# Packing two tiles of a feed-forward stage on the 128 partitions, with a written order for its last groups

### What does this kernel compute?

```python
scores = jnp.einsum('bnesd,bntd->bnest', q, k) * d ** 0.5 + causal
att = jax.nn.softmax(scores, axis=-1)
qkv = jnp.einsum('bnest,bntd->bnesd', att, v)
...
gs = jax.nn.softmax(jnp.einsum('bnsf,nef->bnse', out, gate_w) + gate_b[None, :, None, :], axis=-1)
mixed = jnp.einsum('bnsed,bnse->bnsd', out.reshape(b, nh, s, ne, d), gs)
hn = layernorm(mixed + resid, ln_g, ln_b)
fx = f_n.reshape(b, s, nh, d)
pm = fx == 0
hx = jax.nn.relu(jnp.where(pm, 0.0, fx @ fc1_w.T + fc1_b))
hx = jnp.where(pm, 0.0, hx @ fc2_w.T + fc2_b)
hx = layernorm(hx + fx, fnorm_g, fnorm_b)
fout = hx.reshape(b, s, h)
fg = jax.nn.softmax(fout @ fgate_w.T, axis=-1)
return (fout.reshape(b, s, nh, d) * fg[..., None]).reshape(b, s, h)
```

### Which lines change?

The feed-forward groups take four tiles, six times, then three groups of three. Two tiles are turned at once onto all 128 partitions, and both weight matrices and the centring matrix stand twice on the diagonal of a block matrix. The second product's bias, before a row of its weights, is added by a ScalarE pass of its own. The tail tile moves from the 33rd to the 32nd place, and step 32 is the last of the loop. What is left of the last three groups follows in a list `DRAIN` of (group, slot) that every engine walks; the last two groups have storage and PSUM banks of their own, and drop the waits for reuse. The first quarter of the tail stack is sent as soon as each part is there and the rest in steps 1 to 3; the copies of `h1` are issued one step sooner and ahead of the later parts.

```diff
-GT = 3
-CGROUPS = TILES // GT
+GT = 4
+FULL, STEADY = 6, 7
+SIZES = (GT,) * FULL + (3, 3, 3)
+CGROUPS = len(SIZES)
+FIRST = tuple(sum(SIZES[:g]) for g in range(CGROUPS))
+TAIL_TILE = B - 1
 def slot_step(g, k):
-    return GT * g + GT + 2 + k
+    return FIRST[g] + SIZES[g] + 1 + k
+LAST_STEP = B
+DRAIN = ((7, 2), (6, 5), None, (5, 8), (7, 3), (8, 0), (6, 6), (8, 1), (8, 2), (7, 4), (7, 5), (8, 3), (6, 7), (7, 6),
+         (8, 4), (8, 5), (6, 8), (8, 6), (7, 7), (8, 7), (7, 8), (8, 8))
...
+        def reused(g):
+            return 0 < g < STEADY
...
             def c_turn1(g, s):
-                for t in range(GT):
-                    mm = pe.transpose(banks[6][0:D, t * P:(t + 1) * P], yn[:, t, :], ident)
+                for j in range(u.blocks):
+                    mm = pe.transpose(at_turn(g)[:, j * P:(j + 1) * P], u.yn2[:, 2 * j:2 * j + 2, :].rearrange("p t d -> p (t d)"), ident)
             def c_first(g, s):
-                pe.matmul(banks[5][0:D, 0:GT * P], w("fc1"), fxT, start=True, stop=True).then_inc(s_fc1, 1)
+                pe.matmul(at_hidden(g), c("fc1"), u.fxT, start=True, stop=True).then_inc(s_fc1, 1)
             def c_second(g, s):
-                pe.matmul(banks[6][0:D, 0:GT * P], fc2_sb[:], hT, start=True, stop=True).then_inc(s_fc2, 1)
+                pe.matmul(at_turn(g), c("fc2"), u.hT, start=True, stop=True).then_inc(s_fc2, 1)
             def c_center2(g, s):
-                for t in range(GT):
-                    mm = pe.matmul(banks[5][:, t * YC:(t + 1) * YC], y2T[:, t * P:(t + 1) * P], w2[:], start=True, stop=True)
+                for j in range(u.blocks):
+                    mm = pe.matmul(at_centre(g)[:, 2 * j * YC:2 * (j + 1) * YC], u.y2T[:, j * P:(j + 1) * P], c("w2"), start=True, stop=True)
...
+            def c_biased(g):
+                act.activation(u.zT, at_turn(g), ACT.Identity, bias=c("fc2_b")).then_inc(s_biased, 1)
...
             # tensor engine, step_b
+                if s == B:
+                    tail_scores(B - 1)
...
+                if s == B:
+                    turn_out(TAIL_TILE)
+                    weigh_b(B - 1)
...
+            for part in DRAIN:
+                if part is None:
+                    turn_out(B)
+                else:
+                    drain(*part)
...
             # sync engine, step_b
                 if s < B:
                     send_m(s)
+                if s < GROUPS:
+                    send_h1(s)
                 if BUFS <= s + 2 < B:
                     send_rest(s + 2)
-                if 1 <= s <= GROUPS:
-                    send_h1(s - 1)
...
             # gpsimd
-                if 1 <= s <= TAIL + NTOK:
-                    send_token(s - 1)
+                if 1 <= s <= PAIRS // 2:
+                    send_tail(2 * s - 2, later, s_tlater_in)
+                    send_tail(2 * s - 1, later, s_tlater_in)
+                elif PAIRS // 2 < s <= PAIRS // 2 + TAIL:
+                    send_token(s - PAIRS // 2 - 1)
+                    send_token(TAIL + s - PAIRS // 2 - 1)
...
+            soon, later = slice(0, DCOLS // 4), slice(DCOLS // 4, DCOLS)
+            pool.wait_ge(s_tsplit, M4.at(0, "high"))
+            send_tails(0)
+            pool.wait_ge(s_tsplit, M4.at(0, "mid"))
+            send_tails(1)
+            pool.tensor_tensor(duos(tparts[:, 2, :]), by_duo(trest[:]), duos(tparts[:, 1, :]), ALU.subtract).then_inc(s_tsplit, 1)
+            pool.wait_ge(s_tsplit, M4.at(0, "low"))
+            send_tails(2)
```

More of the change, by code:

```diff
@@ L53 @@
 P1 = 3
-RING = 9
+RING = 12
 OC = D + NH + NE * NH
@@ L329, in fusion_kernel, with __init__, own @@
[L329 to L336, removed]
+        class Unit:
+            def __init__(self, first, then, n, within=None):
+                self.n = n
+                self.blocks = (n + 1) // 2
+                self.whole = {} if within is None else within.whole
+                wide = self.blocks * P
+                def own(name, take, n, *shape):
+                    if within is None:
+                        self.whole[name] = take(P, n, *shape)
+                    return self.whole[name][:, 0:n]
+                self.y2T = own("y2T", first, wide)
+                self.yh = own("yh", first, n, YC)
+                self.ysq2 = own("ysq2", first, n, D)
+                self.fo = own("fo", first, n, D)
+                self.fo_g = own("fo_g", first, n, D)
+                self.fo_b = own("fo_b", first, n, D)
+                self.fo_h = own("fo_h", first, n, D)
+                self.res = own("res", then, n, D)
+                self.rden = own("rden", then, n * NE, NH)
+                self.pl = own("pl", then, n * NE, NE * NH)
+                self.lgh = own("lgh", then, n, 2, NE * NH)
+                self.lg = own("lg", then, n, NE * NH)
+                self.gm = own("gm", then, n, NH)
+                self.ginv = own("ginv", then, n, NH)
+                self.g2 = own("g2", then, n * NE * NH)
+                self.om = own("om", then, n * NE, D)
+                self.omh = own("omh", then, n, 2, D)
+                self.mixed = own("mixed", then, n, D)
+                self.y = own("y", then, n, D)
+                self.ysq = own("ysq", then, n, D)
+                self.yn2 = own("yn", then, 2 * self.blocks, D)
+                self.yn = self.yn2[:, 0:n]
+                self.var_1 = own("var_1", then, n * NH)
+                self.eps_1 = own("eps_1", then, n * NH)
+                self.rs_1 = own("rs_1", then, n * NH)
+                self.fxT = own("fxT", then, wide)
+                self.hT = own("hT", then, wide)
+                self.zT = own("zT", then, wide)
+                self.var_2 = own("var_2", then, n * NH)
+                self.eps_2 = own("eps_2", then, n * NH)
+                self.rs_2 = own("rs_2", then, n * NH)
+                self.hp = own("hp", then, n * NH, NH)
+                self.hg = own("hg", then, n, NH)
+                self.hm = own("hm", then, n)
+                self.hinv = own("hinv", then, n)
@@ L338, in fusion_kernel, with unit @@
+        below = Carve(arena, B * D)
+        late.take(P, B * D)
+        o_ring = late.take(P, RING, NE, OC)
+        steady = Unit(below.take, late.take, GT)
+        short = Unit(None, None, SIZES[FULL], steady)
+        ends = [Unit(late2.take, room.take, SIZES[STEADY + i]) for i, room in enumerate((late, late2))]
+        def unit(g):
+            return steady if g < FULL else short if g < STEADY else ends[g - STEADY]
+        def reused(g):
+            return 0 < g < STEADY
         banks = [ctx.enter_context(nc.psum_tensor(f"bank{i}", [P, 512], F32)) for i in range(8)]
@@ L460, in c_at, with wide, at_turn, at_hidden @@
         def c_at(s, k):
-            g, left = divmod(s - slot_step(0, k), GT)
-            return g if left == 0 and 0 <= g < CGROUPS else None
+            if s > LAST_STEP:
+                return None
+            found = [g for g in range(CGROUPS - 1) if slot_step(g, k) == s]
+            return found[0] if found else None
+        def wide(g):
+            return unit(g).blocks * P
+        def at_turn(g):
+            return banks[6 if g < STEADY else 2 + g - STEADY][:, 0:wide(g)]
+        def at_hidden(g):
+            return banks[5][:, 0:wide(g)] if g < STEADY else banks[2 + g - STEADY][:, wide(g):2 * wide(g)]
+        def at_centre(g):
+            return banks[5 if g < STEADY else 2 + g - STEADY][:, 0:2 * unit(g).blocks * YC]
+        def place(i):
+            return {TAIL_TILE: B, B: TAIL_TILE}.get(i, i)
+        def h1_of(g):
+            return h1c[:, FIRST[g]:FIRST[g] + SIZES[g], :]
         def tiles_of(g):
-            return o_ring[:, GT * g % RING:GT * g % RING + GT]
+            at = FIRST[g] % RING
+            return o_ring[:, at:at + SIZES[g]]
         def duos(v):
@@ L474, in duo_at @@
         def duo_at(s):
-            return (s - 3) // DUO if s >= 3 and s % DUO == 1 and s - 2 < B else None
+            if s == B:
+                return LAST_DUO
+            return (s - 3) // DUO if 3 <= s < B and s % DUO == 1 else None
         def rounds(b):
@@ L524, in send_out @@
                 sp.wait_ge(s_v8, V8.at(g, "res"))
-                first = g * GT
-                n = min(GT, B - first)
+                first, n, res = FIRST[g], SIZES[g], unit(g).res
+                n = min(n, B - first)
                 sp.dma_start(out[first:first + n, 0:MAIN, :].rearrange("b t d -> t b d"), res[:, 0:n, :]).then_inc(s_c_out, 16)
-                if n < GT:
+                if g == TAIL_GROUP:
                     sp.dma_start(out[:, MAIN:S, :], res[:, n, :]).then_inc(s_c_out, 16)
@@ L548, in _ @@
                 step_b(s)
+            for part in DRAIN:
+                if part is not None and part[1] == 8:
+                    send_out(part[0])
             sp.wait_ge(s_c_out, 16 * (CGROUPS + 1))
@@ L619, in nonzero, with deviation1, deviation2 @@
```

(132 more changed lines are left out.)

242 lines of the change are left out of this document (123 added, 119 removed).

### What did one profiled run look like?

The page is one execution under the profiler, slowest core; times in us unless marked ns, Lnnn a source line. Parts: engine busy times, 40 slices in busy tenths (PEclk is TensorE's granted clock), DMA queues, the critical chain, the costliest instruction groups (busy, mean ns, idle before and its releaser), DMA issues. The chain is left out here.

```text
span 442.7 us, 8668 instructions
## 1 busy us (share of the span) xinstructions
PE 365.2 (82%) x2876; PEld 219.3 (50%) x2876; DVE 296.3 (67%) x800; ACT 197.9 (45%) x529; POOL 157.4 (36%) x211
## 2 busy tenths in 40 slices
PE   1678998685979889999799998999988999886441
PEld 1556776562545445565454564554545545434110
DVE  4836876252635826877758879488795887956733
ACT  1333675313544534465435464364553655452110
POOL 4520324216222140244333333352523525143253
PEclk9868999657997968999979999699998999996555
DMA  9510001216222222222222222122222222100000
GB/s 184 145 67 2 2 1 37 61 39 103 51 67 66 73 69 65 72 63 57 54 50 62 60 66 56 45 59 55 64 59 58 56 61 58 26 11 10 0 9 18
DMA packets 59626, 23.94 MB, mean 54 GB/s; under 512 B 33182, under 2 KB 58974, under 8 KB 59582
## 3 DMA queue, kind: packets, MB, share of 16 engines
q1 hardware_dynamic: 56304, 19.92, 19.4%
q10 hardware_dynamic: 2654, 2.39, 2.0%
q0 software_dynamic: 624, 1.08, 1.1%
HBM read 4.39 MB, written 1.08 MB: 12 GB/s over the span
## 5 line engine op out<-in xcount | busy, mean ns | idle before, releaser
L1210 DVE TENSOR_REDUCE mx<-bank 128x4 f32<-128x512 f32 (+1 forms) x96 | 64.2, 684 | 46.1 <-PE bank L1663 46.1
L869 ACT ACTIVATE o_flat<-bank 128x512 f32<-128x512 f32 x128 | 74.2, 588 | 26.6 <-PE bank L1677 25.6
L592 POOL TENSOR_TENSOR parts<-rest,parts 128x388 bf16<-128x388 f32 x32 | 30.0, 938 | 120.2 <-ACT parts L795 120.1
L1676 PE MATMUL bank<-masks_sb 128*128 128x512 bf16 x128 | 50.5, 394 | 8.7 <-DMA qstack<-mpartsT 7.4
L627 POOL TENSOR_TENSOR arena<-arena,half_neg 128x12 f32<-128x12 f32 x22 | 50.5, 2293 | 1.7
L1677 PE MATMUL bank<-qstack,kstack 99*128 99x512 bf16 x128 | 50.4, 394 | 0.0
L1659 PE MATMUL bank<-masks_sb 128*128 128x512 bf16 x96 | 41.1, 428 | 7.7 <-DVE mx L1210 6.7
L791 ACT ACTIVATE parts<-bank 128x388 bf16<-128x388 f32 x32 | 15.8, 493 | 67.6 <-PE bank L1543 67.6
L1663 PEld LDWEIGHTS bank<-kstack,qstack 96*128 96x128 bf16 x512 | 34.3, 106 | 15.8 <-issue 6.1
L1663 PE MATMUL bank<-kstack,qstack 96*128 96x128 bf16 (+1 forms) x512 | 41.9, 219 | 0.0
L1690 PE MATMUL bank<-o_flat,va 128*32 128x512 f32 x256 | 38.0, 669 | 0.4 <-ACT o_flat L869 0.4
(11 more groups left out here) (247 smaller groups left out, 706.1 us busy)
## 6 DMA issues: line engine op xcount, KB each, us to landing
qstack<-parts SPq DMA_DIRECT2D x192, 64.0 KB, 2.4
kstack<-parts SPq DMA_DIRECT2D x192, 16.5 KB, 1.9
arena<-in_txt SPq DMA_DIRECT2D x4, 256.0 KB, 9.6
h1c<-arena SPq DMA_DIRECT2D x8, 124.0 KB
out<-arena SPq DMA_DIRECT2D x10, 96.0 KB, 2.0
k<-in_c ACTq DMA_DIRECT2D x1, 712.5 KB
arena<-in_masks ACTq DMA_DIRECT2D x1, 646.0 KB, 5.5
tstack<-tparts POOLq DMA_DIRECT2D x6, 96.0 KB, 3.9
```

Of the source, the lines that this page charges most:

```text
L592: pool.tensor_tensor(parts[b % BUFS][:, 2, :], rest[:], parts[b % BUFS][:, 1, :], ALU.subtract).then_inc(s_low, 1)
L869: act.activation(pT[:, n, :], banks[2 + n % 2][:, :], ACT.Exp).then_inc(s_ex, 1)
L1210: dve.tensor_reduce(dst, banks[k % 2][:, :].rearrange("p (a t) -> p a t", t=keys), axis=AX, op=ALU.max).then_inc(s_p1_free, 1)
L1676: pe.matmul(bank[:, :], ident_bf, mask_cols, start=True, stop=False)
```

### What were the times without the change?

| what | value |
|---|---|
| median of 3 runs | 443.08 us (440.1 to 444.99) |
| profiled execution, its own time | 444.5 us |
| its span, mean granted clock | 442.7 us, 0.872 |
| TensorE busy | 365.2 us (82%) |
| VectorE busy | 296.3 us (67%) |
| ScalarE, GpSimd busy | 197.9, 157.4 us |

### Did it help?

Change in run time: -4.6%.

The changed kernel takes 422.88 us (median of 4 runs, 421.77 to 425.9) where the kernel before took 444.03 us on the same chip: a ratio of 0.954, 95% interval 0.945 to 0.963. The profiled execution has a span of 421.9 us, 20.8 less than before, at a mean granted clock of 0.918 (before 0.872). Some executions of a kernel come out more than 1.5% above its fastest one; the ratios leave such slow ones out.

What follows compares the result with a forecast made beforehand. The prediction took TensorE to pace the second half of the batch loop, with the end the largest piece. It summed 9 (loop) + 5 (start and maxima waits) + 10 (end) = 24 us, so 419 us, 8 in 10 between 408 and 431.

Steps and rivals of the forecast that it cites:

- The end: Behind the batch loop: tail tile brought forward and groups interleaved, last gates near 400 instead of 409.1 us, worth about 10 us.
- the chain behind them: From the last group's gates to its result: narrower, but one more bias pass and other groups between; stays near 30 us.
- The start: Loop's start: a quarter of the tail stack sent first returns about 3 us, copies issued sooner about 2 us.
- that of the maxima: TensorE's 7.4 us of waits for row maxima transfers, sharing a queue with early copies: sooner copies return about 2 us.
- The loop: Second half of the batch loop, TensorE setting the pace: 9 of 11 us of freed feed-forward passes shorten it.
- strongest case against itself: GpSimd tail copies delay low parts, VectorE bursts, maxima chain sets loop rate, engines stall at the end: nothing gained, 446 us.

### Why was the prediction right in size and half wrong in cause?

**The main cause.** 9.8 of the 20.8 us that the profiled execution got shorter lie behind the last turning of the row maxima (TensorE turns them once for each batch), where 55.4 us became 45.6, and most of it is the written order. With the old order of the left-over slots (a slot is one piece of a group's work) put back, and nothing else, this stretch took 52.8 us, because VectorE stood again for 11.6 us before GpSimd's powers (about 2.3 us each) instead of 1.4 us. The other 11 us are the loop over the batches, 8.7 us, and its start, 2.3 us.

**The end, forecast at 10 us, came at 9.8.** The prediction gave the whole of it to an earlier start of the last group's gates and said that the chain behind them would stay near 30 us. Both moved: counted from the last turning of the maxima the gates begin 15.9 us on (392.21 - 376.30) instead of 21.8, which is 5.9 us, and from the gates to the end of the last result it is 26.9 us (392.21 to 419.11) instead of 30.8. The old order put back alone made this chain 31.1 us again, and the gates came 19.1 us on. That the two add up to the forecast is luck: the sum is right, and nearly half of it lies in a chain that was to stay as it was.

**The start, forecast at 3 us for the tail stack and 2 us for the row maxima.** TensorE's wait for the tail stack fell from 4.2 to 1.3 us, near the 3 us. The start as a whole came 2.3 us sooner, and with all copies put back as they were the changed kernel's profiled span was 425.3 us against 421.9, so 3.4 us, where 5 were forecast. The term that failed is that of the maxima: the wait for them did not shrink but rose from 7.4 to 20.2 us, and the early copies that share the queue are not the cause: with all of them put back as they were it was still 16.4 us.

**The loop, forecast at 9 us, came at 8.7, but the reason given for it fell.** The prediction held that TensorE sets the pace and that 9 of some 11 us of freed passes would come back. That step was wrong, and that 8.7 is near 9 is luck. With the passes of the six groups of four issued twice, about 10 us of TensorE's time by the starts in the trace, the span rose by 2.4 us and the loop by 4.5 us, and SyncE's queue of transfers got no new breaks (3.3 us). The loop of the changed kernel is paced by SyncE's issues of transfers: thirteen a step, most of them 0.6 us long and 0.04 us apart, and one more of 0.7 us in the first eight steps. The proof is one edit: with the transfer of the maxima issued by ScalarE instead, the changed kernel took 405.9 us, its loop 12.8 us less, and the 20.2 us of wait were gone. The same edit to the kernel before gave 1% (441.5 us against 445.8), because there the queue stood idle between its issues for 12.2 us, which became 27.1 us.

**What the loop gained is the queue's idle time.** SyncE has nearly the same issues between the third and the last turning of the maxima, 376 of 235.9 us before and 374 of 237.2 us after; the breaks between them fell from 12.2 to 3.4 us. With such a list the loop could gain not much more than those breaks, however much TensorE and VectorE were freed: packing freed about 12 us of TensorE's time (by the starts in the traces 2.7 us for a group of three before and 1.8 us for a group of four after, on 27 tiles), and the groups of four about 20 us of VectorE's (their work on 27 tiles fell from 101.6 to 81.4 us). In two places the prediction's step held for the kernel before: 7.5 of its 12.2 us are two breaks in which SyncE waited for ScalarE's copy of projections that TensorE, at 1.2 GHz there, computed late.

**What stays open.** Which edit closed the breaks is not settled. Put back, none opened them again: they were 2.6 us with TensorE's and VectorE's work put back together, 2.5 us with the copies put back, 1.6 us with groups of three. The loops of these three were longer than the changed kernel's by 3.6, 1.5 and 2.6 us, but each rests on one profiled execution, and the timed ratios to the kernel before (0.954, 0.961 and 0.956, against 0.954 for the change itself) don't part them. The clock doesn't decide either. TensorE stood at the lower of its two levels, 1.2 GHz, for 34 us of the loop before and for 17 us after; with the copies put back it was 37 us, and yet the breaks were 2.5 us and the loop took 265.3 us. So the changed kernel's queue bears low stretches that opened breaks before, but the version with both engines' work put back had only 7 us of them, and doesn't show what that work would have cost there. The clock fell behind stretches in which TensorE had been busy for 4.3 and 4.1 of 5 us (before, ahead of 220 and 278 us) and for 2.7 of 5 us (after, ahead of 304 us); what makes it fall these runs don't show.

**The prediction's strongest case against itself** had small transfers on GpSimd delay others and the loop's rate set by the chain of maxima, and the gain eaten. The second half of it is real: the chain of maxima, with the queue in it, does set the pace now. It didn't make the kernel slower; it capped the gain.

### What carries over to other kernels?

Before counting freed engine time as time won, add up the queue that issues the transfers: number of issues a step times their length in the trace. If that sum is near the length of a step, the most that an engine's smaller work can bring is about the queue's idle time, here 12.2 us in 272.6. The Trainium skill, "DMA: Bandwidth & Descriptors", section "Issuing engines are not separate DMA queues", says that issuing from several engines saves only the time on the sequencer, "which is usually small relative to the DMA itself". The first half agrees with this case: the transfers keep the 16 engines busy for a quarter of the time (25.3% between 112 and 376 us), and moving one issue in thirteen to another engine took 12.8 us off the loop, less than the 23 us for which these 29 issues, 0.76 us each with 0.04 us behind, had held SyncE. The second half misleads here: an issue is short beside its transfer, 0.6 us to a landing of 1.9 to 2.3 us, but thirteen of them one behind another are the step.

At the end of a program, where nothing new comes in, the order in which the left-over pieces are written decides how much of a slow unit's latency is hidden; look for the pairs of (engine, releaser) with equal waits, like four of 2.7 us, and put other groups' work between.

### What did the runs show of the hardware that I had not expected?

An issue on SyncE takes about 0.6 us for a transfer that lands in 1.9 to 2.3 us, and this hardly depends on its size (64 or 16.5 KB); for the small one of the maxima (12 KB) it takes 0.75 to 0.78 us. Some issues are longer: those of more than 0.9 us came 9 times in the loop before and 13 times after, and 9 to 16 times in the other versions, whether their queue had breaks or not. So the queue's length is not quite fixed: the mean of an issue was 0.627 us before, 0.634 us after, and 0.643 us at most (both engines' work put back). Two of the 13 (1.66 us from 176.21 and 1.64 us from 194.26) the profile counts as waits for GpSimd's low part, which ended 0.1 us before they did; for the others it names no wait of that length. One of these, between issues of usual length:

```profile
342.78 0.60 SPq L569 DMA_DIRECT2D kstack<-parts  x1
343.43 1.73 SPq L567 DMA_DIRECT2D qstack<-parts  x1
345.20 1.24 SPq L569 DMA_DIRECT2D kstack<-parts  x2
```

ScalarE issues the same small transfer in about the same time, 0.71 to 0.74 us, and, busy for 134 of that loop's 251 us, had it to spare.

A matrix product of 384 columns is shown with two passes of 0.51 us, but a second one issued behind it moves the next instruction by 0.70 us only; the cost of an added pass is read from starts, not from durations.
